# The ends of a composed filter: corrections added to its results instead of results made from scratch

## What was changed

The ends are no longer made from scratch. The edge stages compute what the composed filter takes from positions beyond the edges of the inner layers, and the negative of that is added to the filter's results; only the last result of a sample (right end, upper rows) is still made from scratch. Accordingly `xnew` and `xlast` now write all 512 columns. The operands of the edge stages lie with the sample innermost, 6, 3, 8 and 5 columns a sample instead of 8, 8, 10 and 8.

Matmul columns of each stage on TensorE (every matmul is two passes):

| stage | before | after |
|---|---|---|
| 0 (L563) | 2 x 384 | 2 x 192 |
| 1 (L573) | 4 x 256 | 1 x 128, 6 x 64 |
| 2 (L582) | 2 x 384 | 2 x 192, 2 x 64 |
| 3 (L591) | 4 x 128 | 6 x 64 |

Three of the matmuls of stage 1 and all six of stage 3 have 64 output rows instead of 128.

```diff
@@ TensorE
             def edge(k, stage):
+                def mm(out_ap, w, a, first, last):
+                    return pe.matmul(out_ap, w, a, start=first, stop=last, skip_group_check=True)
+
+                def at(bank, slot, n=1, rows=slice(0, 128)):
+                    return ps[rows, bank, slot * NB:(slot + n) * NB]
...
                 if stage == 0:
...
-                    o = ps[:, EP, 0:NB * 6].rearrange("p (s e c) -> p s e c", s=NB, e=2)
-                    xv = xe[:, :, :].rearrange("p s (e c) -> p s e c", e=2)
                     for d in range(2):
-                        m = pe.matmul(o, w0f[:, k, 2 * d:2 * d + 2, :], xv[:, :, :, d:d + 3], start=(d == 0), stop=(d == 1),
-                                      skip_group_check=True)
+                        m = mm(at(EP, 0, 3), w0f[:, k, 2 * d:2 * d + 2, :], xe[:, 3 * d:3 * d + 3, :], d == 0, d == 1)
                     m.then_inc(s["zE"], 1)
                 elif stage == 1:
...
-                    for tile, ab, at in ((0, 0, 0), (2, 0, 1), (1, 1, 1), (3, 1, 2)):
-                        o = ps[:, EP + 1, ab * NB * 4:(ab + 1) * NB * 4].rearrange("p (s e c) -> p s e c", s=NB, e=2)
-                        m = pe.matmul(o, yt[:, k, 2 * tile:2 * tile + 2, :], zv[:, :, :, at:at + 2], start=(tile < 2),
-                                      stop=(tile >= 2), skip_group_check=True)
-                    m.then_inc(s["yE"], 1)
+                    mm(at(EP + 1, Y_IN, 2), yt[:, k, 2:4, :], ze[:, Z_L:Z_R1 + 1:2, :], True, False)
+                    mm(at(EP + 1, Y_R2), yt[:, k, 6:8, :], ze[:, Z_R2, :], False, True)
+                    mm(at(EP + 1, Y_R1), yt[:, k, 4:6, :], ze[:, Z_R1, :], True, True)
+                    mm(at(EP + 1, Y_OUT), yt[:, k, 0:2, :], ze[:, Z_L, :], True, True)
+                    mm(at(EP + 1, Y_RX, 1, top), yt[:, k, 6, :], ze[:, Z_R1, :], True, True)
+                    mm(at(EP + 1, Y_RX, 1, low), yt[:, k, 1, :], ze[:, Z_R1, :], True, False)
+                    mm(at(EP + 1, Y_RX, 1, low), yt[:, k, 5, :], ze[:, Z_R2, :], False, True).then_inc(s["yE"], 1)
                 elif stage == 2:
...
-                    for d in range(2):
-                        m = pe.matmul(o, st_[:, k, 2 * d:2 * d + 2, :], yv[:, :, :, d + 1:d + 4], start=(d == 0),
-                                      stop=(d == 1), skip_group_check=True)
-                    m.then_inc(s["sE"], 1)
+                    mm(at(EP, S_R2, 3), st_[:, k, 0:2, :], ye[:, P_R2:P_L + 1, :], True, False)
+                    mm(at(EP, S_R2, 3), st_[:, k, 2:4, :], ye[:, Q_R2:Q_L + 1, :], False, True)
+                    mm(at(EP, S_L), st_[:, k, 4:6, :], ye[:, B_L, :], True, True)
+                    mm(at(EP, S_R), st_[:, k, 6:8, :], ye[:, B_R, :], True, True).then_inc(s["sE"], 1)
                 else:
...
-                    for tile in range(4):
-                        m = pe.matmul(o, ot[:, k, 2 * tile:2 * tile + 2, :], sv_[:, :, tile, :], start=(tile == 0),
-                                      stop=(tile == 3), skip_group_check=True)
-                    m.then_inc(s["oE"], 1)
+                    mm(at(EP + 1, LEFT, 1, top), ot[:, k, 0, :], se[:, S_L, :], True, True)
+                    mm(at(EP + 1, LEFT, 1, low), ot[:, k, 0, :], se[:, S_OUT, :], True, False)
+                    mm(at(EP + 1, RIGHT, 1, top), ot[:, k, 0, :], se[:, S_R2, :], True, False)
+                    mm(at(EP + 1, LEFT, 1, low), ot[:, k, 1, :], se[:, S_L, :], False, True)
+                    mm(at(EP + 1, RIGHT, 1, top), ot[:, k, 1, :], se[:, S_R1, :], False, True)
+                    mm(at(EP + 1, RIGHT, 1, low), ot[:, k, 2, :], se[:, S_R, :], True, True).then_inc(s["oE"], 1)
@@ VectorE
-                dve.scalar_tensor_tensor(X[:, sl, 1:M], ps[:, OP + n % 2, 1:M], tab["D3"][:, k, b:b + 1], X[:, sl, 1:M],
+                dve.scalar_tensor_tensor(X[:, sl, 0:M], ps[:, OP + n % 2, :], tab["D3"][:, k, b:b + 1], X[:, sl, 0:M],
                                          ALU.mult, ALU.add).then_inc(s["xnew"], 1)
...
             def xlast():
-                dve.wait_ge(s["xb"], b + 1)
+                dve.wait_ge(s["oed"], b + 1)
...
                 else:
                     dve.wait_ge(s["oE"], k + 1)
-                    dve.tensor_tensor(oe[:, :, :], ps[:, EP + 1, 0:NB * 2].rearrange("p (e s) -> p s e", e=2),
-                                      t("D3", 2), ALU.mult).then_inc(s["ov"], 1)
+                    if k >= 2:
+                        dve.wait_ge(s["eap"], NG * (k - 1))
+                    o, d3, e = got(EP + 1, 2), t("D3", 2), en[:, k % 2]
+                    dve.scalar_tensor_tensor(e[C:128], o[C:128], -1.0, d3[C:128], ALU.mult, ALU.mult)
+                    dve.scalar_tensor_tensor(e[0:C, LEFT], o[0:C, LEFT], -1.0, d3[0:C, 0], ALU.mult, ALU.mult)
+                    dve.tensor_tensor(e[0:C, RIGHT], o[0:C, RIGHT], d3[0:C, 0], ALU.mult).then_inc(s["ov"], 1)
@@ GpSimd: build (8 and 8 slots before, NY = 8 and NO = 3 after)
-                    w = src[:, t, :].unsqueeze(1).broadcast_to([128, 8, C])
-                    c = ecoef[:, i, :, t].unsqueeze(2).broadcast_to([128, 8, C])
+                    w = src[:, t, :].unsqueeze(1).broadcast_to([128, n, C])
+                    c = ecoef[:, of, t].unsqueeze(2).broadcast_to([128, n, C])
@@ GpSimd: edge_y
-                for h in range(2):
-                    pool.wait_ge(s["yv"], 2 * k + 1 + h)
-                    yf = ye[h * C:(h + 1) * C, :, 1 + h:9 + h]
-                    sig(pool.tensor_tensor(yf, yf, per_sample("ub", k, 8)[h * C:(h + 1) * C], ALU.add))
-                fence()
-                sig(pool.tensor_tensor(ye[0:C, :, 1], ye[0:C, :, 1], uq[0:C], ALU.add))
-                sig(pool.tensor_tensor(ye[C:128, :, 9], ye[C:128, :, 9], uq[C:128], ALU.add), "ye")
+                pool.wait_ge(s["yv"], k + 1)
+                fence()
+                ub = per_sample("ub", k, 3)
+                link(pool.tensor_tensor(ye[:, P_R2:P_L + 1], yq[:, Y_R2:Y_OUT + 1], ub, ALU.add))
+                sig(pool.tensor_tensor(ye[0:C, Q_R2:B_R + 1:B_R - Q_R2], yq[0:C, Y_R1:Y_RX + 1:2], ub[0:C, 0:2], ALU.add))
+                sig(pool.tensor_tensor(ye[0:C, Q_L], yq[0:C, Y_IN], ub[0:C, 0], ALU.add))
+                sig(pool.tensor_tensor(ye[C:128, Q_R1:B_L + 1:2], yq[C:128, Y_R2:Y_OUT + 1:2], ub[C:128, 0:2], ALU.add))
+                sig(pool.tensor_tensor(ye[C:128, Q_R2], yq[C:128, Y_RX], ub[C:128, 0], ALU.add))
+                fence()
+                sig(pool.tensor_tensor(ye[C:128, P_R1], ye[C:128, P_R1], ye[C:128, B_R], ALU.subtract), "ye")
@@ GpSimd: finish (edge_apply likewise)
-                sig(pool.tensor_copy(X[C:128, sl, 0:M:M - 1], ev[C:128]))
-                sig(pool.tensor_copy(X[0:C, sl, 1:M + 1:M - 1], ev[0:C]), "oed")
+                at, to = X[C:128, sl, 0:M:M - 1], X[0:C, sl, 1:M + 1:M - 1]
+                sig(pool.tensor_tensor(at, at, ev[C:128], ALU.add))
+                sig(pool.tensor_tensor(to, to, ev[0:C], ALU.add), "oed")
```

More of the change, by code:

```diff
@@ L47 @@
 WALL = OFF_W0 + 4 * C
-YT, OT, ST = 0, 8 * C, 17 * C
-NSET = 4 * C
+NY, NO, NS_ = 8, 3, 8
+YT, OT, ST = 0, NY * C, (NY + NO) * C
+NSET = NS_ * C
 HEAD = NB + 2 * NL + C
-SMALL = HEAD + 7 * K + 2 * 8 * K
+SMALL = HEAD + 7 * K + (8 + 3) * K
 LT = {2: 0, 0: 1, 3: 2}
@@ L57 @@
 ZP, OP, VG, EP = 0, 2, 4, 6
+LEFT, RIGHT = 0, 1
+Z_L, Z_R2, Z_R1 = 0, 1, 2
+Y_IN, Y_R2, Y_R1, Y_OUT, Y_RX = 0, 1, 2, 3, 4
+P_R2, P_R1, P_L, Q_R2, Q_R1, Q_L, B_L, B_R = range(8)
+S_R2, S_R1, S_OUT, S_L, S_R = range(5)
+ENDS = ((0, 1), (M - 2, M - 1), (M - 1, M))
 def blur_table():
@@ L74, in edge_tables @@
     up, down = (0.25, 0.75, 0.75, 0.25), (0.125, 0.375, 0.375, 0.125)
-    y = np.zeros((2, 8, K), np.float32)
-    o = np.zeros((2, 8, K), np.float32)
+    y = np.zeros((2, NY, K), np.float32)
+    o = np.zeros((2, NO, K), np.float32)
     for half in range(2):
-        for tile in range(4):
[L79 to L89, removed]
+        for t in range(K):
+            for slot in range(NY):
+                u = 2 * half + t - (slot - 2) + 1
+                if 0 <= u < 4:
+                    y[half, slot, t] = up[u]
+            for slot in range(NO):
+                e = 2 * slot + half
+                if 0 <= e - t < 4:
+                    o[half, slot, t] = down[e - t]
+    return np.concatenate([np.repeat(a.reshape(2, -1), C, axis=0) for a in (y, o)], axis=1)
 def build(nc, x, ends, pack, taps, w3in, small, sets, out):
@@ L140, in build @@
         gl = [sb(f"gl{i}", [128, QS // 2, 8, C], F32R) for i in range(3)]
[L142 to L150, removed]
+        xr = sb("xr", [128, 6, NB])
+        xe = sb("xe", [128, 6, NB])
+        ze = sb("ze", [128, 3, NB])
+        yq = sb("yq", [128, 5, NB])
+        ye = sb("ye", [128, 8, NB])
+        se = sb("se", [128, 5, NB])
+        en = sb("en", [128, 2, 2, NB])
+        warm = sb("warm", [128, GS])
         eps = sb("eps", [128, 1])
@@ L170, in build @@
         coef = misc[:, HEAD:HEAD + 7 * K]
```

(147 more changed lines are left out.)

2 lines of the change are left out of this document (removed).

## What the kernel has to compute

```python
TYPES = ('same', 'upsample', 'same', 'downsample')
def _layer(x, style, w, b, mw, mb, typ):
    s = style @ mw.T + mb
    weight = SCALE * w * s[:, None, :, None]
    demod = lax.rsqrt(jnp.sum(weight * weight, axis=(2, 3)) + EPS)
    weight = weight * demod[:, :, None, None]
    if typ == 'same':         # pad (1, 1)
        out = jax.vmap(_conv_same)(x, weight) + b[None, :, None]
    elif typ == 'upsample':   # stride 2, transposed
        out = jax.vmap(_conv_up)(x, weight.transpose(0, 2, 1, 3)) + b[None, :, None]
        out = _blur(out, 2.0 * blur_k, (1, 1))
    elif typ == 'downsample': # stride 2
        xb = _blur(x, blur_k, (2, 2))
        out = jax.vmap(_conv_down)(xb, weight) + b[None, :, None]
    return out
...
x = x + _L0_cond_ref(x, cond_512, ...)   # and so on for L1, L2, L3
```

## Where the time went without the edit

| | |
|---|---|
| time, median of 3 runs | 1372.57 us (1372.25 to 1374.08) |
| profiled execution: its time, its span | 1372.23 us, 1370.4 us |
| TensorE busy | 1364.3 us (100% of the span), 7045 matmuls |
| VectorE busy | 1026.2 us (75%) |
| ScalarE busy | 720.4 us (53%) |
| GpSimd busy | 332.1 us (24%) |
| chain that ended last | TensorE 98%, VectorE 2% |
| TensorE's idle time with a releaser | 2.8 us in all, 4 waits |
| granted TensorE clock, mean | 1.0 |

### Its profile

The page is one execution under the profiler, slowest core; times in us unless marked ns, Lnnn a source line. Parts: engine busy times, 40 slices in busy tenths (PEclk is TensorE's granted clock), DMA queues, the critical chain, the costliest instruction groups (busy, mean ns, idle before and its releaser), DMA issues.

```text
span 1370.4 us, 20040 instructions
## 1 busy us (share of the span) xinstructions
PE 1364.3 (100%) x7045; PEld 1145.1 (84%) x7045; DVE 1026.2 (75%) x1593; ACT 720.4 (53%) x1206; POOL 332.1 (24%) x599
## 2 busy tenths in 40 slices
PE   9999999999999999999999999999999999999999
PEld 7888888888888888888888888888888888888887
DVE  8878977767676897776777789677677676776775
ACT  6454544545445454454454455545546466566564
POOL 3202154232322211421122121151112331222210
PEclk9999999999999999999999999999999999999999
DMA  7333133331333313333223332233332063123311
GB/s 259 120 108 109 56 119 108 120 108 52 111 108 109 108 48 116 116 112 116 85 78 116 102 114 65 99 108 128 108 116 86 0 175 119 58 105 116 116 47 69
DMA packets 75361, 140.80 MB, mean 103 GB/s; under 512 B 6720, under 2 KB 8896, under 8 KB 75264
## 3 DMA queue, kind: packets, MB, share of 16 engines
q1 hardware_dynamic: 74896, 139.26, 29.9%
q10 hardware_dynamic: 368, 0.28, 0.1%
HBM read 71.94 MB, written 67.24 MB: 102 GB/s over the span
## 4 chain that ended last, share of the span: by engine, by line
PE 98%; DVE 2%; issue 0%; ACT 0%; DVEq 0%; ACTq 0%
PE ps L439 95%; PE ps L370 1%; PE ps L573 1%; PE ps L582 0%; PE ps L563 0%; DVE xl L926 0%; PE ps L591 0%; DVE vf L965 0%; PE ps L419 0%; DVE zl L932 0%; DVE X L941 0%; DVE gp L983 0%; DVE vh L972 0%; DVE gl L989 0%; DVE vl L970 0%
## 5 line engine op out<-in xcount | busy, mean ns | idle before, releaser
L706 ACT ACTIVATE zh<-ps,t_bx 128x512 fp32r<-128x512 f32 x256 | 176.3, 689 | 595.8 <-PE ps L439 593.6
L439 PE MATMUL ps<-zh,gh 128*128 128x512 f32 (+1 forms) x1028 | 409.2, 398 | 0.0
L439 PE MATMUL ps<-zl,gh 128*128 128x512 f32 (+1 forms) x1028 | 405.0, 394 | 0.0
L439 PE MATMUL ps<-zh,gl 128*128 128x512 f32 (+1 forms) x1028 | 281.9, 395 | 0.0
L932 DVE SCALAR_TENSOR_TENSOR zl<-ps,t_bx,zh 128x512 fp32r<-128x512 f32 x256 | 190.7, 745 | 80.3 <-ACT zh L706 80.3
L439 PEld LDWEIGHTS ps<-zh,gh 128*128 128x128 f32 x1028 | 193.6, 188 | 44.9 <-DVE zl L932 0.4
L439 PEld LDWEIGHTS ps<-zh,gl 128*128 128x128 f32 x1028 | 193.5, 188 | 44.8
L439 PEld LDWEIGHTS ps<-zl,gh 128*128 128x128 f32 x1028 | 193.8, 188 | 43.7 <-issue 0.2
L941 DVE SCALAR_TENSOR_TENSOR X<-ps,t_D,X 128x511 f32<-128x511 f32 x255 | 190.2, 746 | 47.4 <-PE ps L439 47.0
L1197 POOL TENSOR_TENSOR w3h<-w3q,w3h 64x256 fp32r<-64x256 f32 x63 | 49.4, 785 | 634.1 <-ACT w3h L719 632.3
L926 DVE SCALAR_TENSOR_TENSOR xl<-X,t_S,xh 128x513 fp32r<-128x513 f32 x256 | 196.8, 769 | 8.2 <-ACT xh L694 6.0
(11 more groups left out here) (191 smaller groups left out, 1867.3 us busy)
## 6 DMA issues: line engine op xcount, KB each, us to landing
out_x<-X SPq DMA_DIRECT2D x255, 256.5 KB, 2.9
X<-out_x SPq DMA_DIRECT2D x96, 513.0 KB, 6.4
X<-x_in SPq DMA_DIRECT2D x32, 513.0 KB, 6.7
pk<-taps_in SPq DMA_DIRECT2D x3, 512.0 KB, 12.4
pk<-pack_in SPq DMA_DIRECT2D x3, 352.0 KB, 12.3
pk<-sets_in SPq DMA_DIRECT2D x4, 128.0 KB, 2.1
xe<-ends_in SPq DMA_DIRECT2D x1, 256.0 KB, 11.4
pk<-taps_in SPq DMA_DIRECT2D x2, 96.0 KB, 3.9
```

The costliest lines, as they stand in the source:

```text
L439: return pe.matmul(out_ap, a, b, start=first, stop=last, skip_group_check=True)
L706: act.activation(zh[n % 2][:, ZPAD:ZPAD + M], ps[:, ZP + n % 2, :], IDENT, bias=tab["bx"][:, k, b:b + 1]).then_inc(s["zhi"], 1)
```

## Expected

The prediction took TensorE, busy 100% of the span, to bound the kernel. Edge bursts falling from 21.2 to 12.4 us gain 8.8 us, less 0.8 us for short passes: about 8 us, so 1364.6 us, range 1362.0 to 1367.8 us.

## On the chip

New time over old: 0.9954, so close to no change.

The kernel after takes 1366.75 us (median of 5 runs, 1365.86 to 1367.85) against 1372.57 us (1372.12 to 1374.08): 5.8 us less, a ratio of 0.9954 with a 95% interval of 0.9940 to 0.9969. The span of the profiled execution went from 1370.4 to 1364.9 us.

The account below looks back on a forecast made before the run.

Parts of the forecast that it names:

- That TensorE alone counts: Whole kernel: each microsecond the edge stages give back on TensorE comes off the time; VectorE and GpSimd work lies beside the chain.
- count nothing there: Last tile: its correction on GpSimd delays only the first half of the last store, so nothing was taken for it.
- The cost of the old bursts: Edge stages before, on TensorE: 23.9 us busy in four blocks, about 21.2 us without the overlap of 16 bursts' last passes.
- The cost of the new bursts: Edge stages after, on TensorE: 14,336 columns at 0.86 ns, 12.4 us, a gain of 8.8 us before the 0.8 us allowance.
- The bound that the prediction named: 40 short passes with 128 output rows: at most the 0.10 us between starts of 128-column passes, losing 1.8 us; 0.8 taken.
- That ceiling: 72 narrow passes (64 columns, 64 output rows): no more than 43 ns each, from sixteen such passes taking 0.69 us.
- The way to the other side: Edge stages: 112 short passes can't hide 191 ns weight loads, 27.6 us against 21.2, time 1379.0 us; chance of slower 0.02.

## Review

### Why the prediction was right, and which term was mis-sized

**What decided the time.** The kernel became 5.8 us faster because the small float32 matmuls for the sample ends, which run on a TensorE that is busy for 100% of the span, take 15.3 us in four blocks instead of 21.2 us. Giving them their old shapes again, with everything else of the change kept, put 5.3 us back (1372.07 us); the bursts of that kernel are 5.3 us longer in its trace. (A burst is the run of small matmuls of one edge stage; every matmul of it is two passes.)

**That TensorE alone counts** was right. The kernel after has the same four waits on TensorE as before, 2.7 us in all, none at an edge matmul. GpSimd's busy time fell from 332.1 to 317.6 us and VectorE's from 1026.2 to 1015.7 us, and with both kept low the old shapes gave the gain back. VectorE's only new wait, for GpSimd's correction of the last tile, ended 0.38 us before the next half was released, so it was right to count nothing there.

**The cost of the old bursts** was right: an estimated 21.2 us, measured 4 x 5.30 = 21.2 us.

**The cost of the new bursts was the mis-sized term.** The prediction priced the new passes by their columns, at 0.86 ns each, and added 0.8 us for short passes with 128 output rows: 13.2 us. Measured are 15.3 us, so the gain was 5.9 us in the bursts and not 8. The forecast of 1364.6 us was 2.15 us too low, and its range, up to 1367.8 us, held the 1366.75 us. (It counted 144 new passes; there are 152. The sum goes by columns, so this changed nothing in it.)

- The 40 passes with 64 columns and 128 output rows start 112 ns apart, but for the first of each row of them (56 to 59 ns), and not 55 ns. By columns they cost 2.2 us, by this spacing 4.5 us; 0.8 us of the difference had been allowed for, so some 1.5 us were missing. The bound that the prediction named, the spacing of passes of 128 columns, was not a bound but the price, and it was read too low: 0.10 us is 0.80 us for eight passes, of which the last is followed after 31 ns; the others start 108 to 112 ns apart. At 112 ns the loss for all 40 is 2.3 us and not the 1.8 us that the prediction named. With the columns of these passes doubled the kernel took 1366.69 us instead of 1366.75 us, and its bursts 0.2 us more in four blocks, where a price by columns asks for 2.2 us: up to 128 the columns are all but free. The weight loads of these passes start 111 or 112 ns apart at 64 columns and at 128. Passes with 64 output rows and the same 64 columns follow 58 ns apart when they write the same half of the output. With 128 output rows instead of 64 in stage 3 (48 passes, same columns) its burst went from 0.70 to 1.34 us and the kernel took 1369.64 us; that edit also ended the turns that neighbouring matmuls take between the two halves, which are a saving of their own. So it is the number of output rows, the width of the weights, that sets the price of a short pass; that it does so through the load of the weights is read from the starts. The Trainium skill, TensorE: Matmul & The Clock Gate, section LDWEIGHTS (loading the stationary operand), puts a weight load at the columns of the weights (the output rows here) divided by 1.2 in nanoseconds, an estimate of 107 ns for 128 of them. The 112 ns measured here lie close to it.
- The 24 passes with 64 output rows in stage 1 cost about 0.51 us a block (its 1.41 us less eight wide passes at 112 ns), 85 ns each and not 55 ns: 0.7 us more in four blocks. They stand right behind wide passes, and the change of width shows in the starts: 205 ns to the first of them, then 7 and 100 ns. That the change of width makes those steps is read from the starts and was not tried by itself.
- In stage 3 the twelve narrow passes cost 58 ns each, near the 55 ns of the sum, but by luck: they run at 29 ns on average, and the late entry (0.09 us) and the exit (0.15 us) make up the rest. The prediction also held that narrow passes cost no more than 43 ns, from sixteen of them that are busy for 0.69 us. That ceiling was wrong: by the starts in the trace of the kernel before those sixteen cost 0.80 us with their late entry and exit, 50 ns each.
- The layout of the operands gave 0.5 us that the prediction did not have: with the old shapes and the new layout a pass of 256 columns started 215 ns after the one before and not 226 ns. This is a part of the 5.9 us, counted at the old shapes; the layout was not tried by itself.

**The way to the other side**, that each short pass would cost its whole recorded weight load of about 0.19 us, did not come about: the loads are recorded at 188 to 191 ns each, yet the passes start 112 ns apart, so successive loads overlap. The danger was half there: what sets the price is the step from one load to the next, 112 ns, and not the length of a load.

**The opening.** The profiled execution of the kernel after is 0.34 us late at 75 us. TensorE's timeline at 9 us shows a group of 36 small matmuls that starts 0.16 us later after the change and then takes 1.63 us instead of 1.26 us:

```profile
8.84 1.26 PE L370 MATMUL ps<-scr 64*64 64x64 f32 x36
...
9.00 1.63 PE L376 MATMUL ps<-scr 64*64 64x64 f32 x36
```

The kernel after with the columns of its short wide passes doubled, which has the same program there, took 1.26 us and began its first edge stage at 275.16 us, before both (275.23 and 275.57 us). So this is a difference between executions, and not one of the change.

### What to carry to other kernels

When a matmul is made shorter on a TensorE without idle time, price it by the larger of its columns and the step of its weight loads. Here a float32 pass with 128 output rows started 322 ns after the one before at 384 columns, 162 ns at 192, and 112 ns at both 128 and 64, so below 128 columns only fewer output rows or fewer passes save anything. With 64 output rows, let neighbouring matmuls write different halves of the output. Spacings in the timeline tell this price, the durations of the records don't: both the 188 ns of the loads and the 270 ns of the passes are longer than the steps in which they follow one another. To learn where a gain comes from, put back the shapes of one engine alone and keep the rest.

### What the runs showed of the hardware

- Two matmuls with 64 output rows run side by side when they write different halves. In stage 3 after, where the halves take turns, the passes start in pairs: 7 ns apart, then 52 ns, so two in 59 ns, where passes with 128 output rows and the same columns take 112 ns each. In stage 1 the last two matmuls write the same half, and the passes of the last one are not paired but start 58 ns apart. The setup of a block shows who pairs with whom: its first matmul (L401) writes the upper half, the second the upper and the third the lower one (both L376).

```profile
154.71 0.27 PE L401 MATMUL ps<-scr,wts 64*64 64x64 f32 x1
154.72 0.27 PE L376 MATMUL ps<-scr,wts 64*64 64x64 f32 x1
154.82 0.22 PE L401 MATMUL ps<-scr,wts 64*64 64x64 f32 x1
154.83 0.32 PE L376 MATMUL ps<-scr,wts 64*64 64x64 f32 x3
```

  The two passes of L401 start 107 ns apart, and each has a pass of another matmul 13 or 14 ns behind it. The later one of these two L376 passes raises the semaphore that the program ties to the third matmul, its last. So it is the matmul of the lower half that runs beside L401, ahead of the second matmul, whose passes come 45 ns later and 59 ns apart. So in the even pace half of the rows is worth half of the price, 58 ns for 112, and taking turns another half, 29 ns. The 58 ns are also about what 64 columns cost where no load holds them up: the first of a row of passes with 128 output rows is followed after 56 to 59 ns. The rule of the Trainium skill's TensorE: Matmul & The Clock Gate, section LDWEIGHTS (loading the stationary operand), gives an estimate of 53 ns for a load of 64 columns. The 58 ns in one half lie close to it; two passes in 59 ns in both halves are faster than one load after the other would allow, and the measurement decides.
- A burst of such passes has an entry and an exit: the first starts 326 ns after the 512-column matmul ahead of it instead of 235 ns, and 151 ns pass from the last one to the next wide matmul. For bursts of a few passes this eats a good part of the saving: of stage 3's 0.70 us only about 0.35 us is the even pace (12 times 29 ns).
- The way in which the streamed operand is read shows in the pace of TensorE in some patterns: 256 columns in pieces of two took 226 ns against 215 ns with 64 samples in a row, and 384 columns in pieces of three took 334 ns against 322 ns in stage 2, but 322 ns either way in stage 0. Why stage 0 differs stays open.
